# First layer norm of a transformer layer with tokens on partitions, and DMA transposes into the feature layout

## The chip, the cores and the metric

The kernel runs on one Trainium2 chip, on all 8 cores. Each core computes 1024 of the 8192 tokens on its own; no core talks to another. The metric is device time in microseconds of the slowest core.

## The reference

One layer on x of shape (1, 8192, 2048), in float32:

```python
x = x + attention(layernorm(x))
x = x + ffn(layernorm(x))

layernorm(x) = (x - mean(x)) / sqrt(var(x) + 1e-5)      # over the 2048 features

attention: q, k = split(x @ Wq.T) * SCALE, split(x @ Wk.T);  v = x @ Wv.T
           per token, 32 half heads (16 heads x 2) attend over each other, not over tokens;
           softmax, att1 - lam * att2, times v, rms norm per head, @ Wo.T + bo
ffn:       h = silu(x @ w_gate) * (x @ w_up);  of each 4 neighbours the 2 largest stay;  h @ w_down
```

The matrices are 2048 x 2048 (q, k, v, o) and 2048 x 8192 (gate, up) and 8192 x 2048 (down). The change touches the first layernorm alone.

## The kernel before

**Layout.** Activations lie feature on partitions: a feature chunk is 128 features, there are 16 (NCH), and a half (HALF) is 512 tokens. `act[hf]` holds the normalised input of half hf in bf16, 128 x (16 x 512). Tokens come in blocks b = 0..7 of 128; block b belongs to half b // 4, and `act_block(b)` is its part of `act`. `x1[hf]` holds the residual of a half in f32.

**Order of the work.** `BLOCKS` (lines 44 to 50) is a fixed list of dense blocks that TensorE goes through in order: 16 v blocks of the first half, 16 q, 16 k, then the second half, o, gate and up (g, u), down (d). `dense(n)` (line 379) is 16 matmuls 128x128 by 512 columns into one of three PSUM banks `pd[n % 3]`; it waits until the bank's user of three blocks ago was emptied, and for its weight tile. In a v block (line 399) the activations are the stationary side and the block reads 128 tokens; v blocks 0 to 3 read tokens of block 0 to 3 (with the same four weight tiles), and the rest repeat this for other output columns. In the others (line 409) the weight is stationary, and 512 tokens stream. Work that isn't dense (norm, attention, the 2-of-4 selection) is put behind named positions n of this list on every engine. The engines run their lists independently and meet only at semaphores.

**Queues.** SyncE (SP) issues all weight tiles, 512 KB each, into 8 slots (`tile_in`, line 251), a tile going out when the slot's last user is done; x of blocks 0 to 3 goes between the first weight tiles, straight into `x1[0]`, where it is also the residual; x of blocks 4 and 5 goes into the two buffers `xsb`. GpSimd (POOL) issues the stores of v, x of blocks 6 and 7 (line 292, when block 4 and 5 are normalised), the copies `kd` between SBUF tiles and loads of v for the attention, and at line 314 the residual x of the second half into `x1[1]`.

**The first norm.** x arrives feature on partitions too (`x_d`, transposed on the host). So the mean over features is a sum over partitions, and TensorE makes it. Per token block b: VectorE casts x to bf16 (`ln1_cast`, line 545), ScalarE squares it (`ln1_square`, line 438), TensorE multiplies both with a matrix of 1/2048, 16 + 16 matmuls of 128 columns (`ln1_sums`, lines 332 and 335), ScalarE squares the mean, VectorE subtracts (line 554), ScalarE makes rstd by Ln and Exp (lines 446, 450), and VectorE subtracts the mean from x (line 555) and multiplies by rstd into `act` (line 559). Blocks 0 and 1 stand ahead of the first v block on TensorE, 2 and 3 behind v blocks 0 and 1; each v block i < 4 waits for block i to be applied (line 388). Blocks 4 to 7 are placed among the q blocks by `LN1_AT` = 17, 20, 25, 28: cast and square at that position, sums one later, rstd and the apply two later.

**Eviction.** ScalarE copies v, q and k out of the banks (lines 497, 508), so a bank comes free by ScalarE's list.

Of the kernel before, what the change touches and what calls it, by code (L numbers as in the profile page):

```python
# [16 lines left out]
DIM = 2048  # L17
# [86 lines left out]
def build_program():  # L104
# [3 lines left out]
    x_d = nc.dram_tensor("x", [8, 128, NCH * 128], F32, kind="ExternalInput").ap()  # L108
    wq_d = nc.dram_tensor("wq", [NCH, 128, DIM], BF16, kind="ExternalInput").ap()
# [32 lines left out]
    xbb = [place("xbb%d" % k, 2048, BF16, at=at_b + 4096 * k) for k in range(2)]  # L142
    sqb = [place("sqb%d" % k, 2048, BF16, at=at_b + 8192 + 4096 * k) for k in range(2)]
    m2a = [place("m2a%d" % k, 128, F32, at=at_b + 16384 + 512 * k) for k in range(2)]
    vra = [place("vra%d" % k, 128, F32, at=at_b + 18432 + 512 * k) for k in range(2)]
    rsa = [place("rsa%d" % k, 128, BF16, at=at_b + 20480 + 256 * k) for k in range(2)]
# [41 lines left out]
    def sem(name):  # L188
# [4 lines left out]
    xr_in = sem("x_residual_in")  # L193
# [3 lines left out]
    l1_cast, l1_sq, l1_mm, l1_m2 = sem("ln1_cast"), sem("ln1_square"), sem("ln1_sums"), sem("ln1_mean2")  # L197
    l1_var, l1_log, l1_rs, l1_cen, l1_ap = (sem("ln1_var"), sem("ln1_log"), sem("ln1_rstd"), sem("ln1_centred"),
                                            sem("ln1_applied"))
# [35 lines left out]
    def ln1_banks(b):  # L235
        if b % 2 == 0:
            return lg[:, 0:128], lg[:, 512:640]
        return po[0][:, 0:128], pm[:, 0:128]

# [6 lines left out]
    with nc.Block("main") as blk:  # L246
# [3 lines left out]
        def _(e):  # L250
# [8 lines left out]
            e.dma_start(xs_of(0), x_d[0]).then_inc(x_in[0], 16)  # L259
            for w in range(4):  # L260
                tile_in(w)
                if w < 3:
                    e.dma_start(xs_of(w + 1), x_d[w + 1]).then_inc(x_in[w + 1], 16)
# [14 lines left out]
        def _(e):  # L278
# [3 lines left out]
            for n, (kind, hf, i) in enumerate(BLOCKS):  # L282
# [6 lines left out]
                for b in (6, 7):  # L289
                    if n == LN1_AT[b] - 4:  # L290
                        e.wait_ge(l1_ap, b - 1)
                        e.dma_start(xs_of(b), x_d[b]).then_inc(x_in[b], 16)
                for u in range(16):
                    if n == BASE[u] - 2:
# [10 lines left out]
                        if u >= 2:  # L305
# [3 lines left out]
                                    ).then_inc(v4_in[u % 2], 16)  # L309
                if n == BASE[15] + 2:  # L310
                    e.wait_ge(a_lg, 16)
                    e.wait_ge(kd_in[1], 48 * 8)
                    for b in range(4):
                        e.dma_start(x1[1][:, 2048 * b:2048 * (b + 1)], x_d[4 + b]).then_inc(xr_in, 16)
# [7 lines left out]
        def _(e):  # L322
            def ln1_sums(b):
                mean, ex2 = ln1_banks(b)
                if b == 0:
                    e.wait_ge(c_in, 32)
                e.wait_ge(l1_cast, b + 1)
                e.wait_ge(l1_sq, b + 1)
                if b >= 2:
                    e.wait_ge(l1_ap, b - 1)  # L330
                for c in range(NCH):
                    e.matmul(mean, ones[:, 0:128], xbb[b % 2][:, 128 * c:128 * (c + 1)],  # L332
                             start=(c == 0), stop=(c == NCH - 1))
                for c in range(NCH):
                    ins = e.matmul(ex2, ones[:, 0:128], sqb[b % 2][:, 128 * c:128 * (c + 1)],  # L335
                                   start=(c == 0), stop=(c == NCH - 1))
                ins.then_inc(l1_mm, 1)

# [40 lines left out]
            def dense(n):  # L379
# [53 lines left out]
        def _(e):  # L433
            def ln1_square(b):
                e.wait_ge(x_in[b], 16)
                if b >= 2:
                    e.wait_ge(l1_mm, b - 1)
                e.activation(sqb[b % 2][:, :], xs_of(b), AF.Square).then_inc(l1_sq, 1)

            def ln1_rstd(b):  # L440
                e.wait_ge(l1_mm, b + 1)
                if b >= 2:
                    e.wait_ge(l1_var, b - 1)
                e.activation(m2a[b % 2][:, :], ln1_banks(b)[0], AF.Square).then_inc(l1_m2, 1)
                e.wait_ge(l1_var, b + 1)
                e.activation(vra[b % 2][:, :], vra[b % 2][:, :], AF.Ln, bias=eps_col).then_inc(l1_log, 1)
                e.wait_ge(l1_log, b + 1)
                if b >= 2:
                    e.wait_ge(l1_ap, b - 1)
                e.activation(rsa[b % 2][:, :], vra[b % 2][:, :], AF.Exp, scale=-0.5).then_inc(l1_rs, 1)  # L450
# [28 lines left out]
            ln1_square(0)  # L479
            ln1_square(1)  # L480
            ln1_rstd(0)
            ln1_square(2)
            ln1_rstd(1)
# [312 lines left out]
```

## Time and profile before

| | |
|---|---|
| median of 3 runs | 1858.84 us (1857.47 to 1858.95) |
| profiled execution, its own time | 1857.94 us |
| its span, slowest core | 1856.4 us (cores 1854.9 to 1856.4) |
| granted TensorE clock, every core | 1.000 |
| TensorE busy | 1832.4 us, 99% |
| VectorE, ScalarE, GpSimd busy | 667.5 (36%), 379.6 (20%), 75.3 us (4%) |
| DMA | 308.06 MB, mean 166 GB/s |

One execution is taken by the hardware profiler. Busy times of engines overlap, so they don't add up to the span. The chain of waits that ended last goes back from the last instruction, at each step to what released it; what isn't on it doesn't set the time. "Idle before" names the time an engine stood still before an instruction and what ended it. A DMA's landing is counted from its issue. The DMA share is the mean busy share of the core's 16 DMA engines. PE is TensorE, PEld its weight load, DVE VectorE, ACT ScalarE, POOL GpSimd, SP SyncE.

### The profile page before, as it was taken

Reading aid. Unit: us, or ns where it says so; the run is one execution under the profiler, and the core shown is the slowest. Engines: PE = TensorE matmul, PEld = TensorE weight load, DVE = VectorE, ACT = ScalarE, POOL = GpSimd, SP = SyncE. Lnnn points to the kernel's source line nnn. Section 1 sums busy time; section 2 is a strip of 40 time slices with the busy share of each in tenths; the row PEclk is TensorE's granted clock in tenths of the full one; section 3 lists DMA queues with packets and bytes.
Section 4 is the critical chain, followed back from the end, with each engine's and each line's share of the span. In section 5 each row is a group of like instructions: output and inputs, shape, how many; then the busy total and the mean of one; then the engine's idle time right before and its main releaser. Section 6 shows DMA issues by size and latency. Waiting matters only on the chain.

```text
span 1856.4 us, 25459 instructions; the slowest of 8 cores (1854.9 to 1856.4 us)
## 1 busy us (share of the span) xinstructions
PE 1832.4 (99%) x9696; PEld 848.8 (46%) x9696; DVE 667.5 (36%) x1000; ACT 379.6 (20%) x479; POOL 75.3 (4%) x124
## 2 busy tenths in 40 slices
PE   5999999999999999999999999999999999999999
PEld 3454454444444444444444444444444444444444
DVE  4030255214555453454243211542443142322411
ACT  3235566322223221221200002100000000000000
POOL 0100111002000000000000010100000000000000
PEclk9999999999999999999999999999999999999999
DMA  7664665545655555544745554644454545445455
GB/s 246 205 202 147 193 188 174 161 137 183 184 162 165 160 158 163 160 151 149 233 155 149 158 193 136 193 151 156 150 157 148 156 151 151 155 148 159 148 152 154
DMA packets 91221, 308.06 MB, mean 166 GB/s; under 512 B 10464, under 2 KB 18912, under 8 KB 89568
## 3 DMA queue, kind: packets, MB, share of 16 engines
q1 hardware_dynamic: 83328, 279.16, 48.6%
q0 software_dynamic: 7776, 27.27, 4.7%
q8 instruction: 81, 1.33, 0.3%
q14 instruction: 36, 0.29, 0.1%
HBM read 285.42 MB, written 12.58 MB: 161 GB/s over the span
## 4 chain that ended last, share of the span: by engine, by line
PE 97%; DVE 1%; DMA 1%; issue 0%; ACT 0%; SPq 0%; DVEq 0%; ACTq 0%
PE pd L409 88%; PE pd L399 6%; DMA ws<-wv 1%; PE lg L358 1%; PE lg L343 0%; PE lg L342 0%; PE po L369 0%; PE pm L377 0%; PE po L332 0%; PE pm L335 0%; PE lg L335 0%; PE lg L332 0%; ACT L472 0%; DVE xbb L555 0%; SPq L255 0%
## 5 line engine op out<-in xcount | busy, mean ns | idle before, releaser
L409 PE MATMUL pd<-act,ws 128*128 128x512 bf16 x5632 | 1231.5, 379 | 0.0
L409 PEld LDWEIGHTS pd<-act,ws 128*128 128x128 bf16 x5632 | 549.0, 98 | 656.6
L409 PE MATMUL pd<-hid,ws 128*128 128x512 bf16 x2048 | 445.9, 379 | 1.0 <-DVE x1A L703 0.7
L409 PEld LDWEIGHTS pd<-hid,ws 128*128 128x128 bf16 x2048 | 199.6, 98 | 242.7 <-issue 3.8
L693 DVE TENSOR_TENSOR hid<-gs,pd 128x512 bf16<-128x512 f32 x128 | 90.7, 709 | 483.2 <-PE pd L409 483.2
L522 ACT ACTIVATE gs<-pd 128x512 f32<-128x512 f32 x128 | 76.4, 597 | 768.7 <-PE pd L409 755.9
L399 PE MATMUL pd<-ws,act 128*128 128x512 bf16 x512 | 112.8, 379 | 5.1 <-DVE act L559 3.6
L703 DVE TENSOR_TENSOR x1B<-x1B,pd 128x512 f32<-128x512 f32 x64 | 43.4, 686 | 152.3 <-PE pd L409 152.3
L703 DVE TENSOR_TENSOR x1A<-x1A,pd 128x512 f32<-128x512 f32 x64 | 44.3, 701 | 113.6 <-PE pd L409 113.6
L399 PEld LDWEIGHTS pd<-ws,act 128*128 128x128 bf16 x512 | 49.7, 98 | 64.7 <-issue 6.2
L617 DVE TENSOR_TENSOR act<-po,rso 128x512 bf16<-128x512 f32 x32 | 34.0, 1063 | 86.5 <-ACT rso L476 86.3
L582 DVE TENSOR_REDUCE amx<-lg 128x32 f32<-128x1024 f32 x16 | 19.6, 1223 | 71.3 <-PE lg L358 71.3
L508 ACT ACTIVATE kB<-pd 128x512 bf16<-128x512 f32 x16 | 37.4, 2338 | 19.3 <-PE pd L409 19.3
L508 ACT ACTIVATE kA<-pd 128x512 bf16<-128x512 f32 x16 | 37.3, 2333 | 19.7 <-PE pd L409 19.7
L522 ACT ACT_TABLE_LOAD x20 | 25.7, 1283 | 75.2 <-PE pd L409 72.6
L513 ACT ACTIVATE xb<-x1B 128x512 bf16<-128x512 f32 x16 | 10.1, 629 | 130.9 <-DVE x1B L685 130.9
L497 ACT ACTIVATE vtk<-pd 128x512 bf16<-128x512 f32 x32 | 19.1, 596 | 74.6 <-PE pd L399 74.6
L685 DVE SCALAR_TENSOR_TENSOR x1A<-pd,cst_s,x1A 128x512 f32<-128x512 f32 x16 | 12.0, 751 | 54.0 <-PE pd L409 54.0
L462 ACT ACTIVATE ex<-lg 128x1024 bf16<-128x1024 f32 x16 | 16.4, 1024 | 69.9 <-DVE lg L586 69.8
L468 ACT ACTIVATE sqo<-po 128x512 bf16<-128x512 f32 x32 | 19.6, 613 | 52.7 <-PE po L369 52.7
L611 DVE STREAM_TRANSPOSE bd<-dm 32x256 bf16<-32x256 bf16 x64 | 27.9, 436 | 5.6 <-DVE dm L604 3.4
L685 DVE SCALAR_TENSOR_TENSOR x1B<-pd,cst_s,x1B 128x512 f32<-128x512 f32 x16 | 12.0, 751 | 49.3 <-PE pd L409 49.3
(95 smaller groups left out, 768.2 us busy)
## 6 DMA issues: line engine op xcount, KB each, us to landing
ws<-wg SPq DMA_DIRECT2D x128, 512.0 KB, 3.5
ws<-wu SPq DMA_DIRECT2D x128, 512.0 KB, 3.5
ws<-wd SPq DMA_DIRECT2D x128, 512.0 KB, 3.5
ws<-wv SPq DMA_DIRECT2D x32, 512.0 KB, 5.1
ws<-wq SPq DMA_DIRECT2D x32, 512.0 KB, 4.5
ws<-wk SPq DMA_DIRECT2D x32, 512.0 KB, 3.6
ws<-wo SPq DMA_DIRECT2D x32, 512.0 KB, 3.8
x1A<-x SPq DMA_DIRECT2D x4, 1024.0 KB, 13.9
```

Of the source, the lines that this page charges most:

```text
L399: ins = e.matmul(bank[:, :], act[hf][:, tok:tok + 128], w_slot(w)[:, 512 * (c % 4):512 * (c % 4 + 1)], start=(c == 0), stop=(c == NCH - 1))
L409: ins = e.matmul(bank[:, :], w_slot(w)[:, 128 * c:128 * (c + 1)], rhs, start=(c == 0), stop=(c == NCH - 1))
L468: e.activation(sqo[:, :], po[k][:, :], AF.Square).then_inc(a_sq, 1)
L497: e.activation(vtk[evicted_v % 4][:, :], pd[n % 3][:, :], AF.Copy).then_inc(v_ev, 1)
L508: e.activation(dst, src, AF.Copy).then_inc(qk_ev, 1)
L522: e.activation(gs[gi % 2][:, :], pd[n % 3][:, :], AF.Silu).then_inc(silu, 1)
L582: e.tensor_reduce(amx[:, :], l3, AX.X, ALU.max).then_inc(a_mx, 1)
L611: e.transpose(bd[u % 2][rows, :].rearrange("p (g c) -> p g c", g=8)[:, :, 32 * tp:32 * tp + 32], dm[rows, :].rearrange("p (g c) -> p g c", ...
L617: e.tensor_tensor(act[u // 8][:, :].rearrange("p (h t) -> p h t", h=H)[:, :, t0:t0 + 32], po[k][:, :].rearrange("p (t h) -> p h t", h=H), ...
L685: e.scalar_tensor_tensor(x1_chunk(hf, i), bank[:, :].rearrange("p (b t) -> p b t", b=4), cst[:, C_BO + i:C_BO + i + 1], x1_chunk(hf, i), A ...
L693: e.tensor_tensor(hid_chunk(q, s), gs[gi % 2][:, :], bank[:, :], ALU.mult).then_inc(hid, 1)
L703: e.tensor_tensor(x1_chunk(hf, co), x1_chunk(hf, co), bank[:, :].rearrange("p (b t) -> p b t", b=4), ALU.add).then_inc(yad, 1)
```

## The change

x is also given in its own layout, tokens on partitions (`xt_d`), and the norm reads this one. Per token block VectorE makes mean and variance over the free dimension with four bn_stats and one bn_aggr, ScalarE makes rstd with Ln and Exp on one column, VectorE normalises in one instruction into a bf16 buffer `xn`, 128 tokens x 2048 features, and ScalarE's queue issues one DMA transpose of it, 512 KB, into the 16 feature chunks of `act_block(b)`. TensorE's sums, the cast, the square and the two-step apply go. v blocks 0 to 3 and the first q block of each half wait for the transposes' semaphores `l1_in`.

Since `x1[0]` now holds x with tokens on partitions, the residual of the first half is loaded again: GpSimd issues 4 transfers of 1 MB of `x_d` behind its last v store of the first half (at q block 0), ahead of x of blocks 6 and 7 on its queue, and the first o block waits for them.

For blocks 4 to 7 the positions are: statistics at `LN1_AT[b]`, rstd and the normalising pass one later, the transpose two later. At the start ScalarE does rstd and transpose of blocks 0 and 1, then of 2 ahead of the eviction of v block 0, and of 3 ahead of that of v block 1; VectorE does statistics and pass of a block before the statistics of the next.

```diff
+    xt_d = nc.dram_tensor("xt", [8, 128, DIM], F32, kind="ExternalInput").ap()
...
@@ sync
-            e.dma_start(xs_of(0), x_d[0]).then_inc(x_in[0], 16)
+            e.dma_start(xs_of(0), xt_d[0]).then_inc(x_in[0], 16)
...
@@ gpsimd
                 for b in (6, 7):
                     if n == LN1_AT[b] - 4:
-                        e.wait_ge(l1_ap, b - 1)
-                        e.dma_start(xs_of(b), x_d[b]).then_inc(x_in[b], 16)
+                        e.wait_ge(l1_nrm, b - 1)
+                        e.dma_start(xs_of(b), xt_d[b]).then_inc(x_in[b], 16)
...
+                if n == AT["q", 0, 0]:
+                    e.wait_ge(l1_nrm, 4)
+                    for b in range(4):
+                        e.dma_start(x1[0][:, 2048 * b:2048 * (b + 1)], x_d[b]).then_inc(xr_in[0], 16)
@@ tensor
-            def ln1_sums(b):
...
                 if kind in "vq" and (kind == "v" and i < 4 and hf == 0):
-                    e.wait_ge(l1_ap, i + 1)
+                    if i == 0:
+                        e.wait_ge(c_in, 32)
+                    e.wait_ge(l1_in[i], 16)
                 if kind == "q" and i == 0:
-                    e.wait_ge(l1_ap, 4 * (hf + 1))
+                    for b in range(4 * hf, 4 * hf + 4):
+                        e.wait_ge(l1_in[b], 16)
...
-            ln1_sums(0)
-            ln1_sums(1)
             for n in range(NB):
                 dense(n)
-                if n < 2:
-                    ln1_sums(n + 2)
-                for b in (4, 5, 6, 7):
-                    if n == LN1_AT[b] + 1:
-                        ln1_sums(b)
@@ scalar
             def ln1_rstd(b):
-                e.wait_ge(l1_mm, b + 1)
...
+                e.wait_ge(l1_mv, b + 1)
+                e.activation(lrs[b % 2][:, :], lmv[b % 2][:, 1:2], AF.Ln, bias=eps_col).then_inc(l1_log, 1)
                 e.wait_ge(l1_log, b + 1)
...
+                e.activation(lrs[b % 2][:, :], lrs[b % 2][:, :], AF.Exp, scale=-0.5).then_inc(l1_rs, 1)
+
+            def ln1_transpose(b):
+
+                e.wait_ge(l1_nrm, b + 1)
+                e.dma_start_transpose(act_block(b), xn[b % 2][:, :]).then_inc(l1_in[b], 16)
...
+            for b in range(2):
+                ln1_rstd(b)
+                ln1_transpose(b)
...
                 for b in (4, 5, 6, 7):
-                    if n == LN1_AT[b]:
-                        ln1_square(b)
+                    if n == LN1_AT[b] + 1:
+                        ln1_rstd(b)
                     if n == LN1_AT[b] + 2:
-                        ln1_rstd(b)
+                        ln1_transpose(b)
@@ vector
+            def ln1_stats(b):
                 e.wait_ge(x_in[b], 16)
                 if b >= 2:
+                    e.wait_ge(l1_rs, b - 1)
+                for k in range(4):
+                    e.bn_stats(lst[b % 2][:, 6 * k:6 * k + 6], xs_of(b)[:, 512 * k:512 * (k + 1)]).then_inc(l1_st, 1)
+                e.wait_ge(l1_st, 4 * (b + 1))
+                e.bn_aggr(lmv[b % 2][:, :], lst[b % 2][:, :]).then_inc(l1_mv, 1)
+
+            def ln1_norm(b):
+                e.wait_ge(l1_mv, b + 1)
+                e.wait_ge(l1_rs, b + 1)
                 if b >= 2:
+                    e.wait_ge(l1_in[b - 2], 16)
+                e.tensor_scalar(xn[b % 2][:, :], xs_of(b), lmv[b % 2][:, 0:1], lrs[b % 2][:, :],
+                                ALU.subtract, ALU.mult).then_inc(l1_nrm, 1)
...
+            for b in range(1, 4):
+                ln1_stats(b)
+                ln1_norm(b)
...
-                    if hf == 1 and i == 0:
-                        e.wait_ge(xr_in, 64)
+                    if i == 0:
+                        e.wait_ge(xr_in[hf], 64)
```

## Rows read from the trace of the kernel before

**Rows 1.** The page: busy time by engine; then the chain that ended last, by line.
```profile
PE 1832.4 (99%) x9696; PEld 848.8 (46%) x9696; DVE 667.5 (36%) x1000; ACT 379.6 (20%) x479; POOL 75.3 (4%) x124
...
PE pd L409 88%; PE pd L399 6%; DMA ws<-wv 1%; PE lg L358 1%; PE lg L343 0%; PE lg L342 0%; PE po L369 0%; PE pm L377 0%; PE po L332 0%; PE pm L335 0%; PE lg L335 0%; PE lg L332 0%; ACT L472 0%; DVE xbb L555 0%; SPq L255 0%
```

**Rows 2.** That chain in order of time, 0 to 150 us: start us, us, what.
```profile
6.67 19.44 DMA ws<-wv
...
26.24 1.02 PE pd L399 x4
...
37.55 1.24 DVE act L559
...
39.03 45.05 PE pd L399 x208
```

**Rows 3.** The same view, the first and the fourth pair of sums.
```profile
94.44 0.89 PE lg L332 x16
95.33 0.89 PE lg L335 x16
...
137.89 0.89 PE po L332 x16
138.78 0.89 PE pm L335 x16
```

**Rows 4.** Timeline, 0 to 70 us: start us, us, engine, line, operation, [idle before].
```profile
9.71 1.28 ACT L438 ACT_TABLE_LOAD   x1 [9.71 <-DMA x1A<-x]
9.73 1.23 DVE L545 CAST xbb<-x1A 128x2048 bf16<-128x2048 f32 x1 [9.73 <-DMA x1A<-x]
...
13.05 1.86 PE L332 MATMUL lg<-xbb,ones_s 128*128 128x128 bf16 x16 [13.05 <-ACT sqb L438]
...
17.71 1.05 PE L332 MATMUL po<-xbb,ones_s 128*128 128x128 bf16 x16 [1.08 <-ACT sqb L438]
...
18.04 2.28 DVE L555 TENSOR_TENSOR xbb<-x1A,lg 128x2048 bf16<-128x2048 f32 x1
...
24.05 0.19 ACT L485 ACTIVATE lex<-lsm 128x2 f32<-128x2 f32 x1
24.84 1.91 ACT L438 ACTIVATE sqb<-x1A 128x2048 bf16<-128x2048 f32 x1 [0.61 <-DMA x1A<-x]
```

**Rows 5.** Transfers of the whole span: KB each, median us from issue to landing.
```profile
ws<-wg SPq DMA_DIRECT2D x128, 512.0 KB, 3.5
...
v<-vd POOLq DMA_DIRECT2D x16, 256.0 KB, 5.1
x1B<-x POOLq DMA_DIRECT2D x4, 1024.0 KB, 14.6
```


**Rows 6.** Stretches: us, busy us of each engine, granted clock, DMA share, GB/s.
```profile
10.00:15.00 5.00, 1.95 (x19) 1.98 (x20) 0.96 (x1) 2.90 (x2) 0.00 (x0) 1.00 1.01 317
...
25.00:30.00 5.00, 3.76 (x42) 2.72 (x43) 3.24 (x5) 2.03 (x2) 0.00 (x0) 1.00 1.00 351
...
35.00:40.00 5.00, 3.72 (x18) 1.58 (x17) 4.38 (x8) 1.79 (x4) 1.08 (x2) 1.00 0.39 157
...
90.00:100.00 10.00, 10.00 (x72) 5.52 (x71) 0.00 (x0) 3.22 (x4) 0.00 (x0) 1.00 0.83 273
...
110.00:120.00 10.00, 10.00 (x48) 4.52 (x47) 4.85 (x4) 2.67 (x6) 0.68 (x1) 1.00 0.64 208
```

**Rows 7.** The page: one costly group, the reduction of 1024 elements.
```profile
L582 DVE TENSOR_REDUCE amx<-lg 128x32 f32<-128x1024 f32 x16 | 19.6, 1223 | 71.3 <-PE lg L358 71.3
```

**Rows 8.** The tile kd, 150 to 420 us: landings of its copies between SBUF tiles.
```profile
DMA to landing us min/median/max: 2.3/5.4/7.3
```

**Rows 9.** DMA queues and landings, 880 to 892 us, during the load of x1B.
```profile
q0 software_dynamic: 373, 2.79, 77.7%
...
ws<-wg SPq DMA_DIRECT2D x2, 512.0 KB, 12.2
```

**Rows 10.** Stretches again, while x1B is loaded.
```profile
890.00:900.00 10.00, 10.00 (x51) 4.70 (x50) 6.47 (x12) 0.60 (x1) 0.00 (x0) 1.00 0.98 320
```

More of the change, by code:

```diff
@@ L141, in build_program @@
     x1 = [place("x1A", NCH * HALF, F32), place("x1B", NCH * HALF, F32, at=at_b)]
[L142 to L146, printed above, removed]
+    xn = [place("xn%d" % k, 2048, BF16, at=at_b + 4096 * k) for k in range(2)]
+    lst = [place("lst%d" % k, 24, F32, at=at_b + 8192 + 128 * k) for k in range(2)]
+    lmv = [place("lmv%d" % k, 2, F32, at=at_b + 8448 + 32 * k) for k in range(2)]
+    lrs = [place("lrs%d" % k, 1, F32, at=at_b + 8512 + 32 * k) for k in range(2)]
     kd = [place("kd%d" % k, 2048, BF16) for k in range(2)]
@@ L192, in build_program @@
     x_in = [sem("x_in%d" % b) for b in range(8)]
-    xr_in = sem("x_residual_in")
+    xr_in = [sem("x_residual_a_in"), sem("x_residual_b_in")]
     w_in = [sem("w_in%d" % k) for k in range(NSLOT)]
@@ L196, in build_program @@
     l_dve, l_act = sem("lambda_dve"), sem("lambda_act")
-    l1_cast, l1_sq, l1_mm, l1_m2 = sem("ln1_cast"), sem("ln1_square"), sem("ln1_sums"), sem("ln1_mean2")
-    l1_var, l1_log, l1_rs, l1_cen, l1_ap = (sem("ln1_var"), sem("ln1_log"), sem("ln1_rstd"), sem("ln1_centred"),
-                                            sem("ln1_applied"))
+    l1_st, l1_mv, l1_log, l1_rs, l1_nrm = (sem("ln1_stats"), sem("ln1_mean_var"), sem("ln1_log"), sem("ln1_rstd"),
+                                           sem("ln1_normed"))
+    l1_in = [sem("ln1_in%d" % b) for b in range(8)]
     v_ev, qk_ev = sem("v_evicted"), sem("qk_evicted")
@@ L262, in _ @@
                 if w < 3:
-                    e.dma_start(xs_of(w + 1), x_d[w + 1]).then_inc(x_in[w + 1], 16)
+                    e.dma_start(xs_of(w + 1), xt_d[w + 1]).then_inc(x_in[w + 1], 16)
             for w in range(4, 8):
@@ L313, in _ @@
                     for b in range(4):
-                        e.dma_start(x1[1][:, 2048 * b:2048 * (b + 1)], x_d[4 + b]).then_inc(xr_in, 16)
+                        e.dma_start(x1[1][:, 2048 * b:2048 * (b + 1)], x_d[4 + b]).then_inc(xr_in[1], 16)
                 if kind == "d" and hf == 0 and i >= 48:
@@ L322, in _ @@
         def _(e):
-            def ln1_sums(b):
[L324 to L337, printed above, removed]
             def ln2_sums(hf, c):
@@ L487, in _ @@
             for n, (kind, hf, i) in enumerate(BLOCKS):
-                if n == 0:
-                    ln1_square(3)
-                    ln1_rstd(2)
-                if n == 1:
-                    ln1_rstd(3)
+                if n < 2:
+                    ln1_rstd(n + 2)
+                    ln1_transpose(n + 2)
                 if kind == "v":
@@ L657, in _ @@
             e.wait_ge(c_in, 32)
-            ln1_cast(0)
-            ln1_cast(1)
+            ln1_stats(0)
+            ln1_norm(0)
             e.tensor_tensor(lpr[:, :], cst[:, C_LQ:C_LQ + 128], cst[:, C_LQ + 128:C_LQ + 256], ALU.mult
@@ L711, in _ @@
                     if n == LN1_AT[b]:
-                        ln1_cast(b)
-                    if n == LN1_AT[b] + 2:
-                        ln1_apply(b)
+                        ln1_stats(b)
+                    if n == LN1_AT[b] + 1:
+                        ln1_norm(b)
                 for u, _ in parts_at(n, "shift"):
@@ L774, in _prep_inputs @@
     }
-    x = f32(inputs["L0_attn_x"]).reshape(NCORES, 8, 128, NCH, 128)
+    xt = f32(inputs["L0_attn_x"]).reshape(NCORES, 8, 128, DIM)
+    x = xt.reshape(NCORES, 8, 128, NCH, 128)
     in_maps = []
@@ L779, in _prep_inputs @@
         m["x"] = np.ascontiguousarray(x[c].transpose(0, 3, 2, 1)).reshape(8, 128, NCH * 128)
+        m["xt"] = np.ascontiguousarray(xt[c])
         in_maps.append(m)
```

46 lines of the change are left out of this document (1 added, 45 removed).

## The prediction

> **What bounds the kernel now.** I read the page first. TensorE is busy for 99% of the span, and the chain that ended last is TensorE for 97% of it, 88% in the dense blocks of line 409 [rows 1]. So an edit is worth what it takes out of TensorE's own queue, or out of the few stretches in which TensorE waits. VectorE (36%) and ScalarE (20%) count only there [rows 1].
>
> The second view was the same chain in order of time, for the first 150 us. Until 39.03 us TensorE is held by others: the fourth weight tile lands at 26.11 (6.67 + 19.44), so the first v block finishes only after that; the fourth v block begins at 39.03, behind the VectorE multiply that ends at 38.79 [rows 2]. From there 208 matmuls, 13 blocks, follow each other without a gap for 45.05 us, 3.47 a block. In the q blocks the chain then holds pairs of sums for the norm, at lines 332 and 335: four pairs, for tokens 512 to 1023, of which the first and the last are shown, 0.89 + 0.89 us each [rows 3]. These are the two places that the change can reach: the start, up to 39.03, and the four pairs.
>
> The third view, the timeline of the start, gives durations and landings [rows 4]; then landing times of transfers [rows 5], and stretches of the span for what the DMA engines carry [rows 6].
>
> **Part 1: sums leave TensorE.** The 32 matmuls of each token block go. For blocks 4 to 7 that is 4 x 1.78 = 7.1 us of pure TensorE time, with nothing else behind it [rows 3]. What replaces them must stay off the path. Per block VectorE does four bn_stats, bn_aggr and one pass, some 5 us (below), in a stretch in which its work is a few us per ten [rows 6]. ScalarE does Ln and Exp on one column and issues the transpose. A q block is evicted by ScalarE; TensorE has three banks, so ScalarE may be late by about two blocks, 2 x 3.47 = 6.9 us, before TensorE notices. A transpose is first read in q blocks of the second half, block 48, over 60 us later. I take -7.1. The four pairs before block 3 (blocks 0 to 3) lie in the waiting stretch and are in Part 2.
>
> **Part 2: the start.** Now the norm of block 3 is what releases the fourth v block. Afterwards it is the landing of the fourth transpose. The steps, by rows:
> - x of block 0 lands at 9.73 [rows 4]. Four bn_stats of 512 elements: no row has one. The reduction of 1024 elements took 1.22 us [rows 7], 1.2 ns an element, which gives 0.61 us; I take 0.65, so 2.6 us for four (bounds 2.3 from the subtraction's 1.11 ns an element [rows 4], and 3.0 with 0.1 us of gap each). bn_aggr on 24 elements: 0.25, between 0.15 and 0.4.
> - ScalarE: Ln and Exp on one column, each like the 2-column Exp, 0.19 us, with three hand-overs of about 0.1: 0.7 us [rows 4]. The first has the table load of 1.28 us ahead of it, and as now that load starts only once the wait before it is over [rows 4]; now it lies beside the cast, then it is in series.
> - The normalising pass reads one f32 tensor of 2048 elements and writes bf16. The cast, with one tensor as source, took 1.23 us; the subtraction, with two, 2.28 [rows 4]. The new pass has one tensor and two per-partition scalars: I take 1.23. At 2.28 each block costs 1.05 more.
> - So block 0: 9.73 + 2.6 + 0.25 + 1.28 + 0.7 + 1.23 + 0.2 of gaps = 16.0. The lambda operations behind it take 0.6. Blocks 1 to 3 are in series on VectorE, since the pass of one stands ahead of the statistics of the next: 2.6 + 0.25 + 0.7 + 1.23 + 0.2 = 5.0 each, ending at 21.6, 26.6 and 31.6. x of block 3 is there by 24.84, before its turn [rows 4].
> - ScalarE issues transpose 3 at 31.8 and it lands L later. This is the unknown term. No row has a transpose; it is 512 KB, SBUF to SBUF, in a stretch in which the DMA engines are full: share 1.00 from 25 to 30 us, and 0.39 from 35 to 40 [rows 6]. From below: the quickest copies between SBUF tiles landed in 2.3 us, a quarter or half the size [rows 8]. From above: 14.6 us for 1 MB behind its like. Between stand 5.4, the median of those copies [rows 8], and 5.1, 256 KB of v in small pieces [rows 5]. I take L = 7, nearest to the small-piece rows for twice the bytes, partly in a queue that has emptied by then. That is 38.8. The pass of blocks 2 and 3 also waits until the transpose two before has left its buffer; at L = 7 (landing near 23 and 28.6) it has, at the 25.4 and 30.4 when it is wanted. From L = 9 on this adds to the path.
> - The transposes take their share of full DMA engines too: two of them are in flight before 26.11, and 1 MB at the 351 GB/s of that stretch is 3 us [rows 6]. The fourth weight tile then lands near 29, the first v block ends near 30, and blocks 1 and 2 (3.47 each) end at 37, still ahead of transpose 3. Transposes and x loads also push each other. For that I add 1.2: the fourth v block starts at 40.0.
>
> Against 39.03 that is +1.0. Best end: the weight tile unchanged and L near 2.3; then 26.24 + 1.02 + 2 x 3.47 = 34.2, so -4.9. Worst end of these terms: L = 14.6, 46.4, +7.4; a pass of 2.28 us in place of 1.23 adds up to 4 (three blocks and the first).
>
> The table load and everything on TensorE's clock also belongs to the start. The first 16 sums took 1.86 us and the third 16 took 1.05, with the column of the granted clock at 1.00 from 10 to 15 us [rows 4, 6]; so the engine was slow in its first matmuls and not later. With the sums gone, the first v block makes that start itself: 12 matmuls at 1.8 times 0.216 are 4.6 us from the landing of transpose 0 at about 23, so 27.7, before the weight tile at 29. I cost it at nothing; if the cover goes, it costs about 2 us.
>
> The Trainium skill, "TensorE: Matmul & The Clock Gate", Part 1, speaks against the change here: TensorE starts at 1.2 GHz and gets 2.4 GHz only after sustained work. The two durations above agree. By that rule alone the sum would be up to 2 us worse, 1854.7.
>
> **Part 3: the second load of x.** 4 MB more, issued by GpSimd behind its last v store, near 86 us; it must be there for the first o block, over 200 us later. It competes with weights and with x of block 6, which queues behind it. The load of x1B is the same thing at another place: its queue took 77.7% of the DMA engines, weights landed in 12.2 us in place of 3.5 [rows 5, 9], and TensorE was busy 10.00 of 10 us [rows 10]. Here from 90 to 100 us the engines are already at 0.83 [rows 6]; but the next weight tiles, issued at 84, are wanted from 98. x of block 6 now waits for about 4 MB, some 15 to 20 us, and lands near 112; its statistics are due on ScalarE at about 123. Cost 0, bounds 0 and 4 (one block's wait).
>
> **Sum.** -7.1 + 1.0 + 0 = -6.1. The profiled execution took 1857.94 (span 1856.4); it becomes 1851.8. The median of the runs is 0.9 above it, so the predicted median is 1858.84 - 6.1 = 1852.7.
>
> **Rivals.**
> 1. The transposes are quick. Steady, idle-like transfers land in 3.5 us [rows 5], and by 32 us the queue is nearly empty. Then the fourth block starts at about 35.5, and the sum is -7.1 - 3.5 = -10.6: 1848.2. For it: it reads and writes tiles of the core, as the copies that landed in 2.3 us did [rows 8]. Against it: three of the four are issued while the share is near 1.00 [rows 6].
> 2. The transposes are slow, and one queues behind the other. If 512 KB costs as much as two of the 256 KB small-piece loads one after the other, 2 x 5.1 = 10.2 us each [rows 5], the fourth lands at 16.0 + 4 x 10.2 = 56.8: +17.8 - 7.1 = +10.7, so 1869.5, slower. It decides from about 7.5 us a transpose (16.0 + 4 x 7.5 = 46: no gain). If it is the issue itself that is long, ScalarE is held meanwhile, and from 7 us on its evictions are late in the q blocks as well. For it: the small-piece load takes longer for 256 KB than a weight tile for 512 KB, 5.1 against 3.5 [rows 5], and a transpose may well be cut finer. Against it: part of each 5.1 us is a start and an end that a larger transfer pays once.
> 3. Half is given back: the slow first matmuls are not covered, or weights are late under the second load, 2 to 4 us. -6.1 + 3 = -3.1: 1855.7. For it: the DMA share of 0.83 to 1.00 in both stretches [rows 6]. Against it: x1B did no harm [rows 10].
> 4. The norm of the start wins nothing and TensorE's time is not got back, because another engine holds the q blocks: VectorE and ScalarE are idle for more than half there [rows 6], so I give it nothing of its own.
>
> A sentence on rival 2 from the pages: the Trainium skill, "VectorE: DVE Perf Modes", The three transpose paths, has 1309 ns for one DMA transpose of 128 x 128; sixteen of these in series are 20.9 us as an estimate, the fourth lands near 100, and the time would be 1912; it has 0.05 of the chances of rival 2. "DMA: Bandwidth & Descriptors", Latency and other measured facts, has 261 GB/s for such transposes, an estimate of 2.0 us of transfer, and the time would be that of rival 1. No row here shows which.
>
> **Chances.** Forecast (start of the fourth block between 37.5 and 42.5, 1850 to 1855.2): 0.42. Rival 1: 0.18. Rival 3: 0.18. Rival 2: 0.22. A difference under 0.2% (3.7 us) is about what a measurement of this kernel can't tell from none: faster is below 1855.1, slower above 1862.5. Faster: 0.41 + 0.18 + 0.06 = 0.65. Same: 0.01 + 0.11 + 0.03 = 0.15. Slower: the rest of rival 2 and a little of 3, 0.20. The range goes from 1846.6 (the best end: -4.9 - 7.1) to 1866, which leaves out most of rival 2; the likeliest case alone has 1850 to 1855.
>
> **What would show it.** In the chain after: no rows of 1.78 us between q blocks (Part 1 right), or new waits of TensorE on ScalarE's evictions (ScalarE held). The start of the fourth v block, near 40, and who released it: a transpose's DMA. The median landing of the transposes near 7 us: under 4, rival 1; over 8, rival 2. The first matmuls of the v blocks at double duration and the time of the fourth weight tile (29 forecast). The pass at 1.23 us, bn_stats at 0.65. In 85 to 115 us, waits of TensorE for weights, or of ScalarE for the statistics of block 6, would show Part 3 wrong. I am wrong as a whole if TensorE waits more than 7 us longer than now before 40 us.

## The result: slower by 1.2%

The changed kernel takes 1881.82 us (median of 4 runs, 1880.96 to 1882.53) against 1858.89 us for the kernel before: a ratio of 1.0123, 95% interval 1.011 to 1.0136. The forecast was 1852.7. Executions in which one half of the cores showed a lower granted clock and a span some per cent longer are left out of every comparison below, and times in brackets are those of the others.

The profile after was read in the same order as before. First the chain that ended last, in order of time, 0 to 160 us, of the changed kernel (start us, us, what):

```profile
1.97 7.74 DMA x1A<-xt
...
16.14 23.59 DMA act<-xn
...
39.97 6.38 PE pd L385 x16
...
49.11 4.61 DMA act<-xn
...
53.96 45.05 PE pd L385 x208
99.01 24.19 PE pd L395 x112
...
123.35 22.95 ACTq L422
...
147.25 12.76 PE pd L395 x49
```

The place of [rows 2] is now taken by the first transpose: it is issued at 16.14 and lands 23.59 us later, and the fourth v block begins at 53.96 where it began at 39.03, +14.9. The pairs of sums of [rows 3] are gone, as forecast; in their place stands one wait of 23 us in ScalarE's queue, at the line that issues the transpose. The first logits of the attention, in the same view of the kernel before and of the changed kernel:

```profile
212.20 1.03 PE lg L358 x36
```

```profile
235.78 1.02 PE lg L341 x29
```

The spans differ by 1880.2 - 1856.4 = 23.8, and 23.6 of it are there by then, so what follows takes equally long in both: 14.9 come from the start and 8.7 from the q blocks (7.1 won, 15.8 lost).

The timeline of the changed kernel (start us, us, engine, line, operation) gives the terms of the norm, beside [rows 4]:

```profile
9.80 2.47 DVE L514 BATCH_NORM_STATS2 lst<-x1A 128x6 f32<-128x512 f32 x4 [9.80 <-DMA x1A<-xt]
12.38 0.26 DVE L516 BATCH_NORM_AGGREGATE lmv<-lst 128x2 f32<-128x24 f32 x1
12.72 1.28 ACT L415 ACT_TABLE_LOAD   x1 [12.72 <-DVE lmv L516]
...
14.72 1.35 DVE L523 TENSOR_SCALAR xn<-x1A,lmv,lrs 128x2048 bf16<-128x2048 f32 x1 [2.08 <-ACT lrs L417]
...
16.14 1.59 ACTq L422 DMA_TRANSPOSE act<-xn  x1
...
21.61 17.88 ACTq L422 DMA_TRANSPOSE act<-xn  x1
...
40.45 1.35 DVE L523 TENSOR_SCALAR xn<-x1A,lmv,lrs 128x2048 bf16<-128x2048 f32 x1 [16.17 <-ACT lrs L417]
```

Two things happen here. Up to the issue the time is as forecast, to 0.1 us: block 0 is normalised at 16.07. Then the second issue holds ScalarE from 21.61 to 39.49, until transpose 0 is as good as landed. The pass of block 2 comes at 40.45 in place of 25, and the hold is not the main reason: rstd of block 2 stands behind it in ScalarE's list, but the pass also writes the buffer that transpose 0 reads and waits for its landing at 39.73. So at the start it is the landing that costs the time; the hold adds at most 0.7 us to this pass.

Why the transpose takes so long is seen in how many packets each queue moved. The DMA queues of the changed kernel in the stretch 25 to 30 us (packets, MB, share of 16 engines; q1 is SyncE's, q10 ScalarE's, q0 GpSimd's):

```profile
q1 hardware_dynamic: 441, 1.61, 93.4%
q10 hardware_dynamic: 435, 0.11, 11.0%
```

and in the stretch 118 to 123 us:

```profile
q0 software_dynamic: 144, 1.04, 66.2%
q1 hardware_dynamic: 142, 0.51, 29.6%
q10 hardware_dynamic: 135, 0.03, 3.4%
```

The counts are equal in both. Over the launch q10 has 16,640 packets for 4.20 MB, 2,080 for a transpose, 252 bytes each in the mean, 130 for each of 16 engines. So while both queues have work an engine takes one packet of each in turn, and each of the 130 turns of a transpose lasts as long as a packet of 4 or 8 KB of a load. At 435 packets in 5 us the 2,080 would take 24 us; at 135 in 5 us, beside two queues, 77.

That 24 is so near the measured 23.6 is chance, for the transpose did not move at one rate. In its first 4 us, 16 to 20, q10 has no packet at all; by 35 us it has 983, less than half. The rest goes when SyncE's queue runs empty. The stretch 35 to 40 us:

```profile
q10 hardware_dynamic: 2122, 0.54, 71.7%
q1 hardware_dynamic: 119, 0.84, 42.4%
```

Of these, 493 and 513 packets of q10 fall in 37 to 38 and 38 to 39 us, beside 22 and 2 of q1. Transpose 4 does the same: one packet from 113 to 118 us, 1,130 more up to 143, and the rest by 146.6, when the loads have drained. A transpose lands when its turns are through or when the neighbours have run empty, whichever comes first; in the changed kernel it was the second. Why the first 4 us bring no packet no run here shows.

The Trainium skill, "DMA: Bandwidth & Descriptors", Queues, rings and completion order, says that each DMA engine goes round-robin between the queue rows that have work, packet by packet; by that rule the time of a small-piece transfer is a number of turns and not a number of bytes, for as long as the other queues have work. The trace agrees: 441 to 435, and 144 to 142 to 135.

What the hold costs in the q blocks is seen in the stretches of the changed kernel (us, then busy us of PE, PEld, DVE, ACT, POOL, granted clock, DMA share, GB/s):

```profile
100.00:110.00 10.00, 10.00 (x48) 4.54 (x47) 0.00 (x0) 1.73 (x4) 2.66 (x5) 1.00 0.87 249
130.00:140.00 10.00, 3.54 (x17) 1.40 (x15) 2.73 (x5) 0.00 (x0) 0.00 (x0) 0.89 1.02 344
140.00:150.00 10.00, 2.75 (x7) 1.02 (x8) 0.00 (x0) 1.57 (x3) 0.00 (x0) 0.50 0.89 246
```

ScalarE has no busy time from 130 to 140: it stands in the issue of transpose 5, evicts nothing, TensorE runs out of banks, stands still, and its granted clock falls to 0.50 (1.2 of 2.4 GHz) in the next stretch. The wait is 13.7 us, and the slower clock behind it makes up the rest of the 15.8. [rows 6] has 10.00 busy in the stretches of ten that it shows there.

### The profile page after: what moved, and what is told of

It is laid out like the page before. It is cut to its first block, busy times and chain, and to the rows that moved or that the text cites. A ratio compares the mean times of both kernels' runs of the same rounds, so it can differ in the third digit from the quotient of the medians.

```text
span 1880.2 us, 24919 instructions; the slowest of 8 cores (1877.2 to 1880.2 us)
## 1 busy us (share of the span) xinstructions
PE 1820.7 (97%) x9440; PEld 833.9 (44%) x9440; DVE 661.2 (35%) x1016; ACT 360.4 (19%) x463; POOL 78.1 (4%) x128
## 3 DMA queue, kind: packets, MB, share of 16 engines
q1 hardware_dynamic: 83328, 279.16, 45.9%
q10 hardware_dynamic: 16640, 4.20, 1.3%
## 4 chain that ended last, share of the span: by engine, by line
PE 94%; DMA 2%; DVE 2%; ACTq 1%; issue 1%; ACT 0%; DVEq 0%; SPq 0%
PE pd L395 86%; PE pd L385 6%; DMA act<-xn 1%; ACTq L422 1%; PE lg L341 1%; DMA x1A<-xt 0%; PE lg L325 0%; PE lg L326 0%; PE po L352 0%; PE pm L360 0%; DVE xn L523 0%; ACT L444 0%; DVE lst L514 0%; DVE mabs L602 0%; DVE mhl L603 0%
## 5 line engine op out<-in xcount | busy, mean ns | idle before, releaser
L395 PE MATMUL pd<-act,ws 128*128 128x512 bf16 x5632 | 1233.1, 379 | 13.7 <-ACT qA L476 13.7
L476 ACT ACTIVATE kB<-pd 128x512 bf16<-128x512 f32 x16 | 37.4, 2338 | 19.3 <-PE pd L395 19.3
L476 ACT ACTIVATE kA<-pd 128x512 bf16<-128x512 f32 x16 | 37.4, 2337 | 19.3 <-PE pd L395 19.3
L523 DVE TENSOR_SCALAR xn<-xsb,lmv,lrs 128x2048 bf16<-128x2048 f32 x4 | 5.4, 1346 | 88.4 <-ACT lrs L417 88.4
L434 ACT ACTIVATE ex<-lg 128x1024 bf16<-128x1024 f32 x16 | 16.4, 1025 | 70.7 <-DVE lg L550 70.6
```

The source lines that it names most:

```text
L395: ins = e.matmul(bank[:, :], w_slot(w)[:, 128 * c:128 * (c + 1)], rhs, start=(c == 0), stop=(c == NCH - 1))
L476: e.activation(dst, src, AF.Copy).then_inc(qk_ev, 1)
```

## The experiments

Theory A, formed from these rows: a DMA transpose is 130 turns an engine, so beside loads it takes 20 to 35 us; and a second issue holds ScalarE until the first is through. Rivals: the second load of x starves TensorE by itself (B); a transpose is slow or holds its issuer whatever runs beside it (C); weights come late in the q blocks (D).

**1. The second load alone, in the kernel before.**

```diff
+                if n == AT["q", 0, 0]:
+                    e.wait_ge(l1_ap, 4)
+                    for b in range(4):
+                        e.dma_start(x1[0][:, 2048 * b:2048 * (b + 1)], x_d[b]).then_inc(xa_in, 16)
...
+                    if hf == 0 and i == 0:
+                        e.wait_ge(xa_in, 64)
```

> The kernel before with the second load of x alone: GpSimd loads 4 MB of x again into x1[0] behind its last v store, the first o block waits for it; the norm is the old one, with no transposes. Theory A (transposes starve behind other traffic and hold ScalarE; the second load does no harm by itself): within 2 us of before, no wait of TensorE between 84 and 200 us. Rival B (the second load starves weights or x of block 6 by itself): the q stretch gets 8 to 16 us longer here too.

Ratio 1.000, 0.9989 to 1.0012. The transfers of this kernel from 80 to 110 us (KB each, median us to landing):

```profile
ws<-wq SPq DMA_DIRECT2D x10, 512.0 KB, 16.4
x1A<-x POOLq DMA_DIRECT2D x4, 1024.0 KB, 18.9
```

Weights land in 16.4 us where [rows 5] has 3.5 for the span, and TensorE doesn't wait. B falls.

**2. The second load only behind the last transpose.**

```diff
-                if n == AT["q", 0, 0]:
-                    e.wait_ge(l1_nrm, 4)
+                if n == AT["k", 0, 2]:
+                    e.wait_ge(l1_in[7], 16)
```

> The changed kernel with the second load of x issued only when the last transpose has landed (it waits for l1_in[7]). Theory A: transposes 4 and 5 meet two queues' traffic less, transpose 4 lands in under 15 us in place of 33, the issue of transpose 5 no longer holds ScalarE for 23 us, and the q stretch gains about 15 us: near 1866. Rival C (a transpose issue holds ScalarE whatever else is on the DMA engines, because it is long by itself): the hold stays at some 20 us and the time near 1881.

Ratio 1.0144, 1.012 to 1.0168 (1884.8, 1888.0): not the 1866 that A gave, and not C's unchanged picture either, for the cores fall apart. Span and clock of cores of this kernel:

```profile
core 1: 1862.7 us, clock 1.000
core 2: 1863.7 us, clock 1.000
core 3: 1883.2 us, clock 0.995
core 4: 1862.5 us, clock 1.000
core 5: 1877.6 us, clock 0.996
```

The median core is at 1865.7, 12 us under the changed kernel's 1878.2, and on six cores transpose 4 lands in 11 to 20 us, in place of 32 to 34 on the cores of the changed kernel. On cores 3 and 5 it still takes 36 and 30, and the issue of transpose 5 holds ScalarE for 25.3 and 21.5 us. The slowest core is the kernel's time. So A holds on most cores, and there is a second cause that it lacks; see experiments 4 and 11.

**3. x of blocks 4 and 5 later.**

```diff
-            for b in (4, 5):
-                e.dma_start(xs_of(b), xt_d[b]).then_inc(x_in[b], 16)
             for w in range(8, len(TILES)):
                 tile_in(w)
+                if w == 11:
+                    for b in (4, 5):
+                        e.dma_start(xs_of(b), xt_d[b]).then_inc(x_in[b], 16)
```

> The changed kernel with x of blocks 4 and 5 (2 MB) loaded behind weight tile 11 in place of at the start. Theory A: transpose 0 lands when the loads of the start have drained, which is 2 MB at some 340 GB/s, 6 us, earlier: near 34 us from the start in place of 39.7, and all after it by as much: near 1876. Rival C: landing unchanged at 39.7, time unchanged.

Ratio 1.0091, 1.0067 to 1.0116 (1875.8, 1877.4), as A gave. The chain of this kernel, 0 to 60 us:

```profile
16.14 17.48 DMA act<-xn
...
33.87 5.94 PE pd L386 x16
```

Transpose 0 lands at 33.6 in place of 39.7. It moves with the end of the loads, which come to their end 6 us sooner; C falls for the landing.

**4. The issues spread.**

```diff
-                    if n == LN1_AT[b] + 2:
+                    if n == {4: LN1_AT[4] + 2, 5: 28, 6: 32, 7: 36}[b]:
                         ln1_transpose(b)
```

> The changed kernel with transposes 5, 6 and 7 issued behind blocks 28, 32 and 36 in place of 22, 27 and 30, so that transpose 5 is not issued while 4 is in flight; the traffic is the same. Theory A (ScalarE stands in the issue until the transpose before has left the queue, and TensorE runs out of emptied banks): transpose 4 still takes about 30 us to land, but TensorE does not wait: the 15 us come back, near 1866. Rival D (TensorE waits in the q stretch because weights come late under the second load): the wait stays, near 1881.

Ratio 1.0095, 1.007 to 1.0119 (1876.7 to 1878.0). The chain of core 1, 100 to 150 us, is one piece:

```profile
99.80 50.29 PE pd L395 x233
```

There transpose 4 takes 39 us to land, longer than in the changed kernel, the weights come as they came, and TensorE doesn't wait: what stopped it was the hold, and D falls. The edit did not part the two transposes, though: on all cores 4 was still in flight (39 to 43 us) when 5 was issued 31 us behind it, and the issue of 5 took 7.6 us on core 1, which the banks covered. That core has a span of 1862.1, 15.5 under its 1877.6 in the changed kernel. But the slowest, core 2, has 1876.4 and 8.5 us of waits of TensorE. The first 2.6 are still in the q blocks: transpose 4 took 41.9 us there, transpose 5 was held for 9.9, and the pass of block 6 waited for the landing of 4, whose buffer it writes. The other 5.9 are among the k blocks, where transposes 6 and 7 take 27 and 23 us to land and hold ScalarE for 11.4 and 10.4 us, beside nothing but weights. These are the second cause again.

**5. Halves.**

```diff
-                e.dma_start_transpose(act_block(b), xn[b % 2][:, :]).then_inc(l1_in[b], 16)
+                for h in range(2):
+                    e.dma_start_transpose(act_block(b)[:, 8 * h:8 * (h + 1)],
+                                          xn[b % 2][:, 1024 * h:1024 * (h + 1)]).then_inc(l1_in[b], 16)
```

> The changed kernel with each transpose issued as two of 1024 columns. What it tells apart is the hold of ScalarE in an issue. Theory A1 (only one transpose can be in flight on the queue): the second half of block 0 is held already, some 10 us, until the first has landed. Theory A2 (the queue has room for an amount, about one transpose of 512 KB): both halves of block 0 go out in about 1 us each, and the first half of block 1 is held some 8 us, its second about as long again. Under both the landing of block 0 stays near 39.7 us and the time within 3 us of 1881.

1881.4. The timeline of this kernel, ScalarE's queue:

```profile
15.55 16.62 ACTq L423 DMA_TRANSPOSE act<-xn  x2
...
34.40 5.26 ACTq L423 DMA_TRANSPOSE act<-xn  x2
```

This is one execution. The first row is two issues, of which the longest took 14.5: the second half of block 0 is held already, from 17.7 to 32.2 us, though the two halves together are no more than the one transpose that went out in 1.6. A2 falls. A1 is nearer, but not exact: at 32.2 some 880 of the first half's 1,040 packets had moved, and it landed at 36.9, so the second was let go before the first had landed.

**6. TensorE kept busy before the first block.**

```diff
+            for j in range(320):
+                e.matmul(lg[:, 0:256], ones[:, 0:128], ones[:, 0:256], start=True, stop=True)
             for n in range(NB):
```

> The changed kernel with 320 extra matmuls (128 x 256 columns of the constant tile into a PSUM bank that nothing reads, work that the reference does not need) on TensorE ahead of the first v block, so that it is not idle before it. Theory: the first v block takes 3.5 us in place of 6.4; its eviction, and with it rstd, pass and transpose of block 3, come 2.9 us earlier, so the whole gains 2 to 3 us: near 1879. Rival: the slow first block is covered by the wait for transpose 3 and nothing is gained.

Ratio 1.0154, 1.0085 to 1.0222 (1882.3 to 1900.1): nothing gained, the time that the rival gave. On the slowest core the first block is at full speed (47 matmuls from 41.43 in 10.34 us), but rstd of block 3 stands behind the issue of transpose 2, which now ends at 46.05, and transpose 3 is issued at 48.8 as before.

This doesn't show that the slow start was covered. The first block began later than in the changed kernel: transpose 0 took 25.0 us on this core, and on other cores the extra matmuls ran on past its landing, by up to 1.9 us. And in the changed kernel the first block, 6.38 us in place of 3.45, is a piece of the chain shown above: the issue of transpose 2 was over at 43.78, and the eviction waited for the block until 46.44. By these rows up to 2.6 us of the slow start were on the path (an estimate); the run as made can't confirm it.

**7. The loads in smaller rows.**

```diff
-                e.dma_start(w_slot(w)[:, :], w_dram[kind][i]).then_inc(w_in[w % NSLOT], 16)
+                for h in range(2):
+                    e.dma_start(w_slot(w)[:, 1024 * h:1024 * (h + 1)], w_dram[kind][i][:, 1024 * h:1024 * (h + 1)]
+                                ).then_inc(w_in[w % NSLOT], 16)
```

and x of blocks 0 to 5 in four pieces of 512 columns each.

> The changed kernel with the same bytes on SyncE's queue in rows of 2 KB in place of 4 and 8 KB (weights in two transfers, x of blocks 0 to 5 in four). Theory A (a DMA engine takes packets in turn, one of 256 bytes of the transpose against one of the loads; so a transpose lands after some 130 turns, and a turn takes as long as the other queue's packet): turns are half as long, transpose 0 lands near 33 us in place of 39.7, transpose 4 a few us earlier than its 33, and the time is near 1872. Rival E (a transpose gets what is left once the loads have drained): it lands at 39.7 again and the time stays near 1881.

Ratio 1.0143, 1.0124 to 1.0163 (1885.9 to 1886.9): the time was forecast wrong (1872), and so was the landing of transpose 0 (33 us; it was 37.4), but not the turns. The queues of this kernel from 28 to 32 us:

```profile
q1 hardware_dynamic: 613, 1.12, 90.7%
q10 hardware_dynamic: 608, 0.16, 18.2%
```

One to one again, at 153 packets a us in place of 88. Its timeline, TensorE:

```profile
37.65 6.45 PE L392 MATMUL pd<-ws,act 128*128 128x512 bf16 x16 [37.65 <-DMA act<-xn]
```

Transpose 0 was issued 0.9 us later than in the changed kernel and landed 2.3 us sooner, some 8 us before the loads had drained; E falls. Here all of its packets moved in turns, beside a full queue. In the changed kernel half of them were spared that, which is why turns 1.7 times as fast gained so little. But smaller rows made the loads themselves slower, 1.12 MB in 4 us where 4 KB rows moved 1.61 in 5, they drained near 45 in place of 39, and transpose 1 waited for that.

**8 and 9. Plain copies, in 256 bytes and in 4 KB.** The tiles are not transposed, so the values behind are others. In the second the v, q and k matmuls read the blocks where they lie.

```diff
-                e.dma_start_transpose(act_block(b), xn[b % 2][:, :]).then_inc(l1_in[b], 16)
+  (8)           e.dma_start(act_block(b), xn[b % 2][:, :].rearrange("p (c t) -> p c t", c=NCH)).then_inc(l1_in[b], 16)
+  (9)           e.dma_start(act[b // 4][:, 2048 * (b % 4):2048 * (b % 4 + 1)], xn[b % 2][:, :]).then_inc(l1_in[b], 16)
```

> The changed kernel with each DMA transpose replaced by a plain copy of the same 512 KB from the same queue into the same places, in pieces of 256 bytes; the tiles are not transposed, so the values that follow are others. It tells the size of the pieces from the transposing itself. Theory A (turns at the DMA engines): the copy has about as many pieces of 256 bytes, so copy 0 lands near 35 to 40 us and copy 4 over 25 us after its issue. If the hold of ScalarE belongs to transposes alone, the issue of copy 1 is short (under 3 us) and the q stretch does not stall: near 1868. Rival F (transposing itself is slow beside other traffic): the plain copies land in under 10 us and the time is near 1853.

Ratio 1.0155, 1.0059 to 1.025 (1875.0, 1876.4, 1901.1). Timeline of the kernel with plain copies in 256 bytes:

```profile
16.22 0.68 ACTq L422 DMA_DIRECT2D act<-xn  x1
...
21.69 12.43 ACTq L422 DMA_DIRECT2D act<-xn  x1
...
41.08 13.32 PE L385 MATMUL pd<-ws,act 128*128 128x512 bf16 x48 [41.08 <-DMA act<-xn]
```

The copy lands in 24.6 us, the transpose in 23.6. F falls: the pieces cost, not the transposing. The hold doesn't belong to transposes alone either, against what I expected: the second copy is held for 12.4 us. It is let go at 34.1, before the first has landed at 40.8, so a plain copy has a little more room than a transpose; the q blocks have a hold of 16.5 us. This run also parts hold and landing at the start: rstd of block 2 is ready at 34.9, yet its copy goes out at 42.4, behind the landing of copy 0.

> As the kernel with plain copies, but in rows of 4 KB (the blocks of act lie contiguous, and the v, q and k matmuls read them there); again nothing is transposed and values are others. Theory A: 8 turns an engine in place of some 128, so copy 0 lands within 6 us of its issue although the loads are under way, no hold, and the fourth v block starts near 36 to 39: near 1852. Rival: it lands late like the others, since any copy beside the loads is starved.

Ratio 0.999, 0.9979 to 1.0002 (1856.7 to 1858.3). The chain of this kernel, 0 to 200 us:

```profile
16.00 9.29 DMA act<-xn
...
25.52 6.51 PE pd L385 x16
...
34.80 8.58 DMA act<-xn
...
43.62 47.43 PE pd L385 x208
```

No issue takes over 0.51 us and, on the slowest core, no copy over 12.0. The same bytes from the same queue beside the same loads land in 9.3 us in place of 24.6, and the kernel is 17 us or more faster. Still, 9.3 us is over the 6 expected (here too q10 has no packet in the first 4 us), and the fourth block starts at 43.6, not at 36 to 39.

**10. Transposes by TensorE.**

```diff
+            def ln1_transpose(b):
...
+                        ins = e.transpose(tp_half(b, h)[:, 128 * c:128 * (c + 1)],
+                                          xn[b % 2][:, 128 * (8 * h + c):128 * (8 * h + c + 1)], ones[:, 256:384])
...
+                    e.activation(act_block(b)[:, 8 * h:8 * (h + 1)],
+                                 tp_half(b, h).rearrange("p (c t) -> p c t", c=8), AF.Copy).then_inc(l1_ap, 1)
```

Blocks 0 and 1 are transposed ahead of the first v block, 2 and 3 behind v blocks 0 and 1, the others behind `LN1_AT[b] + 2`; rstd of block 3 stands ahead of the copy of block 2.

> The changed kernel with its statistics and its pass, but the transposes done by TensorE (16 of 128 x 128 a block against an identity, into PSUM in bf16) and copied out by ScalarE; no DMA transposes. Theory A (what costs is the DMA transposes alone): the start is 3 us shorter than in the kernel before (fourth v block near 36), the q stretch pays 4 x 0.9 us in place of 4 x 1.8, so 6 us under the kernel before, near 1852.5. Rival: the statistics on VectorE are too slow a chain for the start, or the second load bites: not under 1858.

Ratio 0.9966, 0.995 to 0.9982 (1852.6 to 1853.6): faster than both. Its chain, 0 to 170 us:

```profile
21.93 1.87 PE po L408 x16
23.79 4.28 PE pd L388 x16
28.07 0.89 PE lg L408 x16
28.97 3.45 PE pd L388 x16
32.42 0.90 PE po L408 x16
33.32 48.35 PE pd L388 x224
...
95.48 0.89 PE lg L408 x16
```

The third v block starts at 33.32, so the fourth at 36.8 (-2.3 to [rows 2]), and a pair of 1.78 us has become one run of 0.89 (4 x -0.89 = -3.6). The sum, -5.9, is what was measured within its interval. What ScalarE adds, two copies of 1.0 us a block out of PSUM, didn't show in the chain. bn_stats, the single pass and the second load are good; the DMA transposes were the whole loss.

**11. The changed kernel mended from outside.** The edits of 2, 3 and 4 together, and

```diff
+            e.wait_ge(l1_in[1], 16)
             for w in range(4, 8):
                 tile_in(w)
```

> The changed kernel mended from outside, transposes kept: weight tiles 4 to 7 wait until transpose 1 has landed, x of blocks 4 and 5 go behind weight tile 11, the second load of x waits for the last transpose, and transposes 5, 6 and 7 are issued behind blocks 28, 32 and 36. Theory A: transpose 0 lands near 28, the fourth v block starts near 40, and with the 7 us of sums gone the best cores come near 1853; if some cores still have slow packets beside weights, as in the two runs before, the slowest gives 1858 to 1866. Rival: moving the loads starves the v blocks of weights 4 to 7 instead, over 1866.

Ratio 1.0034, 1.0004 to 1.0065 (1860.5 to 1885.3, median 1862.5). Transpose 0 lands at 27 to 28, as expected. But transpose 2, issued at 29.8 on the slowest core beside weight tiles 4 to 7, takes 11.7 us, the third v block starts at 41.8 and the fourth at 45.3, 5 us behind the expectation. Seven cores have spans of 1856.5 to 1860.6, near the kernel before and not the 1853 expected of the best. Core 5 has 1864.0. Its DMA from 174 to 190 us:

```profile
q1 hardware_dynamic: 464, 1.66, 67.5%
q10 hardware_dynamic: 2031, 0.51, 52.4%
```

This is the second cause: weights and one transpose, together 2.2 MB in 16 us at a share near 1, 136 GB/s, where the loads of the start moved 351 [rows 6]. Here the counts are not equal: the packets themselves are slow, while both queues are served. Worked out from the shares, a packet of the transpose took some 0.07 us and one of the weights 0.37, where the changed kernel had 0.02 and 0.17 from 25 to 30 us. It was seen in experiments 2, 4 and 11, for long on some cores and on others only in stretches of 5 us (core 1 of experiment 2, 171 GB/s from 118 to 123 us), always with transposes beside loads at a time when the transpose gets a large part of the packets, and not when all eight cores stand in the same full queues (the changed kernel, where the eight spans lie within 3 us). Whether it is a neighbour core's transposes, HBM or the pieces of the core's own transposes isn't settled: no run here varied one core alone.

## Why the prediction was wrong, step by step

- **What bounds the kernel, Part 1.** Right as far as it went: the four pairs were 7.1 us of TensorE and they are gone. The cover failed. I gave ScalarE 6.9 us of slack and let it "issue the transpose" at no price; the issue of transpose 5 took 23 us. The 6.9 stood in the prediction, and "from 7 us on its evictions are late" stood under rival 2, but a hold was never priced. This is one of the two steps that failed. Measured: 15.8 us lost in the q blocks.
- **Part 2, up to the issue.** 2.47 for four bn_stats (2.6), 0.26 for bn_aggr (0.25), table load in series 1.28, pass 1.35 (1.23), block 0 ready at 16.07 (16.0). Right, with two small misses that cancel.
- **Part 2, the unknown term. This is the other step that failed, and the first on the path.** L was 7, its upper bound 14.6; it was 23.6 at the start and up to 33.6. I took the rows by bytes: 512 KB between 2.3 us for a small copy and 14.6 for 1 MB behind its like. The right unit was turns, and the right end the moment when the loads have drained, if that comes first, as it did. The bound "from above" came from a transfer of 8 KB packets, which has 8 turns an engine where the transpose has 130. The rows that I called small-piece loads landed in 5.1 us as a median of the attention's stretch, where the DMA share was 0.50 to 0.66; not one row of mine had small pieces in a full queue. The wait for the buffer two transposes back, which the prediction named from L = 9 on, held the pass of block 2 until 39.73; the path itself ran through v block 0, whose eviction stands ahead of rstd of block 3. Experiments 3, 7 and 8 show the term; experiment 9 shows that with 4 KB packets L would have been 8.6 to 9.3, still 2 over the 7.
- **Part 2, blocks in series on VectorE.** Missed even with fast copies: rstd of block 3 stands behind the eviction of v block 0 on ScalarE, so with 4 KB copies block 3's copy went out at 34.8 and not at 31.8. The list of ScalarE had to be walked, not only VectorE's.
- **TensorE's slow start.** 6.38 us for the first block is the size forecast (4.6 for twelve matmuls). The cover by the weight tile was gone: transpose 0 landed at 39.73, and the block that it released waited for no weight. Up to 2.6 us of it then lay on the path by the rows of the changed kernel, near the 2 us that the prediction set beside the rule of the Trainium skill; experiment 6 gained nothing, but with a first block that began later, so it neither confirms nor excludes this.
- **Part 3, the second load.** Right by itself (experiment 1). Wrong as company: it made a turn in the q blocks three packets long, two of them large, and transpose 4 landed in 11 to 20 us on six cores once it was gone (experiment 2).
- **The rivals.** Rival 2 is what happened, the transposes slow and one behind the other with ScalarE held; it had 0.22, and its price, 10.2 us each, was taken by bytes again and so came out at 1869.5 for 1881.8. The range reached 1866 because I left most of it out. (Its lower end is 1846.8 by the prediction's own terms, as 34.2 is 4.8 under 39.03; nothing hangs on it.) The sizes of the loads' packets were on the page of the profile (279.16 MB in 83,328 packets); the size of a transpose's pieces no row had, and for that its bounds should have been set by turns, from 256 bytes up, in a full queue.

## What to carry to other kernels

Price a DMA by its packets per engine and by the size of the packets queued beside it, not by its bytes: small pieces (a transpose, a strided copy) beside large loads take number of pieces x time of one neighbour packet, or until the loads run empty, if that comes sooner. Ask what the issuing engine does next: here the second issue held ScalarE until the first was nearly through, and what stood behind it in the q blocks, the evictions, cost as much (15.8 us) as the late landing at the start (14.9). If data must change layout in a stretch full of loads, 16 matmuls of 0.89 us in all and two copies of 1.0 us by ScalarE were cheaper than a transfer of 24.

## What the runs showed of the hardware that was not expected

- A DMA transpose of 512 KB is 2,080 packets of 252 bytes in the mean, and lands in 4.6 us when the queues are nearly empty (the changed kernel at 49.11), in 23.6 beside one load queue, in 33.6 beside two; in both of these half of the packets moved only when the loads had drained.
- The issue of a second transpose on the same queue isn't over until the first has moved all of its packets or, at half the size, some 880 of 1,040; the issuing engine stands: 17.9, 23.0 and 14.5 us. A plain copy in 256-byte pieces has the same hold, somewhat shorter: 12.4 and 16.5.
- Even in packets of 4 KB a copy of 512 KB beside the loads took 9.3 us. Beside the loads of the start the first packet of a copy, as of a transpose, moved some 4 us after the issue (16.0 and 16.1, first packets behind 20).
- In three kernels with transposes beside loads packets were slow on some cores (136 GB/s at a share near 1). The cause is open.
